# First attention: gate diagonals and the maxima's score products in 64x64 tiles, the even and the difference bias side by side

### What is the reference?

```python
buckets = _relative_position_bucket(N, N)
pos_bias = jnp.transpose(rel_embed[buckets], (2, 0, 1))
...
gate_out = gate_a * (gate_b * gru_const - 1.0) + 2.0
gated_bias = gate_out * pos_bias[None]
scores = jnp.einsum('bhid,bhjd->bhij', q, k) * scale + gated_bias
attn = jax.nn.softmax(scores, axis=-1)
out = jnp.einsum('bhij,bhjd->bhid', attn, v)
```

### What does the change do?

A diagonal of 128 gates is now kept as two 64x64 diagonals in each half of the partitions, so that a 64-row product makes 64 rows of the bias: partitions 64 to 127 carry the table of the even keys, partitions 0 to 63 that of the odd less the even ones. For this GpSimd writes the gates twice, two transfers a sequence swap halves of them across the partitions, and the tables are stored as rows of pairs. Each product of a maxima unit, the two biases and the two score products, becomes two products with 64 output rows at tile positions (rows 0 or 64, columns 0 or 64). The next unit's difference bias is issued ahead of the wait for the even bank, and the differences ahead of the even scores. The diff, cut:

```diff
+HALF = P // 2
+PAIRS = (RELW - 1) // 2
+NEAR_PAIRS = (NEAR + HALF) // 2
...
-    skew = (dram("skew_bf16", (H, STRIP * RELW), BF16), dram("skew", (H, STRIP * RELW), F32))
+    skew = (dram("skew_bf16", (2, H, 2, STRIP * PAIRS), BF16), dram("skew", (H, STRIP * RELW), F32))
...
-            gall = first.enter_context(nc.sbuf_tensor("gall", [P, B, NT, H], F32))
+            gall = first.enter_context(nc.sbuf_tensor("gall", [P, B, 2, NT, H], F32))
...
-            tabsb = first.enter_context(nc.sbuf_tensor("tabsb", [P, H, NEAR + 2], BF16))
+            tabsb = first.enter_context(nc.sbuf_tensor("tabsb", [P, H, NEAR_PAIRS], BF16))
...
-        dst, landed, columns = ((tabsb, bf16_tables_in[hg], NEAR + 1), (tabs, f32_tables_in[hg], NEAR))[way]
-        skewed = skew[way][heads, 0:STRIP * (RELW - 1)].rearrange("h (r w) -> r h w", w=RELW - 1)
+        if way == 0:
+            for first in range(0, P, 2 * STRIP):
+                for parity in range(2):
+                    rows = skew[0][first // HALF, heads, parity, 0:STRIP * (PAIRS - 1)]
+                    begin = (OFFSET - first - (HALF if first < HALF else 0)) // 2 - parity
+                    sp.dma_start(tabsb[first + parity:first + 2 * STRIP:2, heads, :],
+                                 rows.rearrange("h (r w) -> r h w", w=PAIRS - 1)[:, :, begin:begin + NEAR_PAIRS]
+                                 ).then_inc(bf16_tables_in[hg], 16)
+            return
...
+                    for kind, rows in enumerate((row_differences, row_evens)):
+                        for parity, row in enumerate(rows):
+                            strip = skew[0][kind, :, parity].rearrange("h (r w) -> h r w", w=PAIRS)
+                            sp.dma_start(strip, row[:].unsqueeze(1).to_broadcast([H, STRIP, PAIRS])).then_inc(s_strip, 16)
...
+                def swap_gates(b):
+                    sp.wait_ge(s_gp, GATE * (b + 1))
+                    sp.dma_start(gall[HALF:, b, 0], gall[0:HALF, b, 0]).then_inc(s_swapped, 16)
+                    sp.dma_start(gall[0:HALF, b, 1], gall[HALF:, b, 1]).then_inc(s_swapped, 16)
...
-                    pool.tensor_copy(gall[:, b], z[:, 3]).then_inc(s_gp, 1)
+                    pool.tensor_copy(gall[:, b], z[:, 3].unsqueeze(1).to_broadcast([P, 2, NT, H])).then_inc(s_gp, 1)
...
-                    for parity, row in enumerate(row_pairs):
-                        last = row_plain[:, parity:RELW - 1 + parity].rearrange("h (c k) -> h c k", k=2)
-                        place = row[:, parity:RELW - 1 + parity].rearrange("h (c k) -> h c k", k=2)
-                        v.tensor_tensor(place[:, :, 1], last[:, :, 1], last[:, :, 0], ALU.subtract).then_inc(s_pairs, 1)
+                    for parity, row in enumerate(row_differences):
+                        pairs = row_plain[:, parity:RELW - 1 + parity].rearrange("h (c k) -> h c k", k=2)
+                        v.tensor_tensor(row[:], pairs[:, :, 1], pairs[:, :, 0], ALU.subtract).then_inc(s_pairs, 1)
...
-                    gate = gall[:, b, t, hg * G:(hg + 1) * G].unsqueeze(2).to_broadcast([P, G, P])
-                    pool.tensor_tensor(DGB[:, t], ident[:].unsqueeze(1).to_broadcast([P, G, P]), gate,
+                    gate = gall[:, b, :, t, hg * G:(hg + 1) * G].rearrange("p k g -> p g k").unsqueeze(3).to_broadcast([P, G, 2, HALF])
+                    pool.tensor_tensor(DGB[:, t].rearrange("p g (k c) -> p g k c", k=2),
+                                       ident_half[:].unsqueeze(1).unsqueeze(1).to_broadcast([P, G, 2, HALF]), gate,
                                        ALU.mult).then_inc(s_dgb, 1)
...
+                    pool.tensor_tensor(ident_half[:], ident[:, 0:HALF], ident[:, HALF:], ALU.add).then_inc(s_blank, 1)
...
+                def row_tile(bank, lo, hi, rows, weights, moving, opens):
+
+                    for half in range(2):
+                        out = slice(half * HALF, (half + 1) * HALF)
+                        x = pe.matmul(bank[out, lo:hi], weights[:, out], moving[half], start=opens, stop=True,
+                                      tile_position=(rows, half * HALF), skip_group_check=True)
+                    return x
+
+
                 def bias(bank, i, g, hg, odd):
 
                     c0, c1 = max(0, P * i - BEFORE), min(N, P * (i + 1) + BEFORE)
-                    at = c0 - P * i + BEFORE
-                    head = hg * G + g
-                    pe.matmul(bank[:, c0 // 2:c1 // 2], DGB[:, i, g, :], tabsb[:, head, at + odd:at + c1 - c0:2],
-                              start=True, stop=True, skip_group_check=True)
+                    rows = 0 if odd else HALF
+                    row = slice(rows, rows + HALF)
+                    table = tabsb[row, hg * G + g, :]
+                    moving = []
+                    for half in range(2):
+                        at = (c0 - P * i + BEFORE + (HALF if half == 0 else 0)) // 2
+                        moving.append(table[:, at:at + (c1 - c0) // 2])
+                    row_tile(bank, c0 // 2, c1 // 2, rows, DGB[row, i, g, :], moving, True)
 
 
                 def difference_bias(n, hg, u):
@@ -1555,30 +1592,29 @@
 
                     i, (g,), *_ = todo_m[u]
                     at = n % SETS
-                    pe.matmul(pair_banks(n, u)[1], QA[at][0:EVEN_ROW, g, i * P:(i + 1) * P],
-                              DA[at][:, g, :], start=False, stop=True,
-                              skip_group_check=True).then_inc(s_diff, 1)
+                    row_tile(pair_banks(n, u)[1], 0, N // 2, 0, QA[at][0:EVEN_ROW, g, i * P:(i + 1) * P],
+                             [DA[at][:, g, :]] * 2, False).then_inc(s_diff, 1)
 
 
                 def pair_scores(n, hg, u):
 
                     i, (g,), *_ = todo_m[u]
+                    at = n % SETS
+                    even = pair_banks(n, u)[0]
+                    if u + 1 < MU:
+                        difference_bias(n, hg, u + 1)
                     if done_before(n, u) > -MAX_0:
                         pe.wait_ge(s_max, MAX_0 + done_before(n, u))
-                    at = n % SETS
-                    even = pair_banks(n, u)[0]
                     bias(even, i, g, hg, 0)
                     if u + 1 < MU:
-                        difference_bias(n, hg, u + 1)
+                        differences(n, u + 1)
                     split = min(N, P * (i + 1) + BEFORE)
                     for c0, c1, rows in ((0, split, WIDE_SH_ROW), (split, N, K_FAR)):
                         if c0 < c1:
-                            x = pe.matmul(even[:, c0 // 2:c1 // 2], QA[at][EVEN_ROW:rows, g, i * P:(i + 1) * P],
-                                          KA[at][EVEN_ROW:rows, g, c0:c1:2], start=False, stop=True, skip_group_check=True)
+                            x = row_tile(even, c0 // 2, c1 // 2, EVEN_ROW, QA[at][EVEN_ROW:rows, g, i * P:(i + 1) * P],
+                                         [KA[at][EVEN_ROW:rows, g, c0:c1:2]] * 2, False)
                     x.then_inc(s_max_mm, 1)
-                    if u + 1 < MU:
-                        differences(n, u + 1)
-                    elif 0 < n < last - 1:
+                    if u + 1 == MU and 0 < n < last - 1:
                         first_differences(n + 1, (hg + 1) % HG)
```

More of the change, by code:

```diff
@@ L291, in load_table @@
         heads = slice(hg * G, (hg + 1) * G)
-        dst, landed, columns = ((tabsb, bf16_tables_in[hg], NEAR + 1), (tabs, f32_tables_in[hg], NEAR))[way]
-        skewed = skew[way][heads, 0:STRIP * (RELW - 1)].rearrange("h (r w) -> r h w", w=RELW - 1)
+        if way == 0:
[7 more added lines that the diff above has]
+            return
+        skewed = skew[1][heads, 0:STRIP * (RELW - 1)].rearrange("h (r w) -> r h w", w=RELW - 1)
         for first in range(0, P, STRIP):
-            sp.dma_start(dst[first:first + STRIP, heads, 0:columns],
-                         skewed[:, :, OFFSET - first:OFFSET - first + columns]).then_inc(landed, 16)
+            sp.dma_start(tabs[first:first + STRIP, heads, :],
+                         skewed[:, :, OFFSET - first:OFFSET - first + NEAR]).then_inc(f32_tables_in[hg], 16)
     with nc.cleanup_on_exit(), ExitStack() as ctx:
@@ L310, in front_a @@
         onehot = sb("onehot", [BUCKETS, 2, RELW], F32)
-        row_plain = sb("row_plain", [H, RELW], F32)
-        row_pairs = [sb(f"row_pairs{n}", [H, RELW], BF16) for n in range(2)]
+        row_evens = [sb(f"row_evens{n}", [H, PAIRS], BF16) for n in range(2)]
+        row_differences = [sb(f"row_differences{n}", [H, PAIRS], BF16) for n in range(2)]
         row_f32 = sb("row_f32", [H, RELW], F32)
@@ L320, in front_a @@
         wscale = sb("wscale", [P, 2, KE], F32)
-        wround = sb("wround", [P, 2, KE, E], F32)
+        wround = sb("wround", [P, KE, E], F32)
         wquant = sb("wquant", [P, KE, E], BF16)
@@ L344, in front_a @@
         zero = rest[0:6 * H, 0]
+        row_plain = rest[0:H, 1, 0:RELW]
         gexp = sb("gexp", [P, NT, 2, H], F32)
@@ L412, in front_a @@
         s_cut = sem("low_part")
```

(35 more changed lines are left out.)

### Where does the old version spend its time?

The page is one execution under the profiler, slowest core; times in us unless marked ns, Lnnn a source line. Parts: engine busy times, 40 slices in busy tenths (PEclk is TensorE's granted clock), DMA queues, the critical chain, the costliest instruction groups (busy, mean ns, idle before and its releaser), DMA issues. The chain is left out here.

```text
span 1020.9 us, 19920 instructions; the slowest of 8 cores (1009.9 to 1020.9 us)
## 1 busy us (share of the span) xinstructions
PE 873.6 (86%) x7356; PEld 367.0 (36%) x7356; DVE 738.1 (72%) x1652; ACT 641.9 (63%) x817; POOL 450.2 (44%) x470
## 2 busy tenths in 40 slices
PE   3974979999999999999988466686999999999862
PEld 1552223333333333333322353332444444442441
DVE  4645678888887878787854696658877788773186
ACT  2345569998989898989877123332666656666511
POOL 7235747676767766676667300145111121222100
PEclk9877579999999999999999878575999999998976
DMA  7288845493836272632140510532234313302021
GB/s 169 30 245 207 145 80 102 85 146 91 129 91 124 50 126 47 111 67 55 43 99 3 175 42 0 135 64 87 35 52 116 69 24 53 53 15 60 13 86 42
DMA packets 69376, 85.84 MB, mean 84 GB/s; under 512 B 22802, under 2 KB 42178, under 8 KB 69055
## 3 DMA queue, kind: packets, MB, share of 16 engines
q1 hardware_dynamic: 65119, 80.89, 38.8%
q10 hardware_dynamic: 3664, 3.41, 1.2%
q0 software_dynamic: 496, 0.26, 0.1%
HBM read 61.62 MB, written 21.77 MB: 82 GB/s over the span
## 5 line engine op out<-in xcount | busy, mean ns | idle before, releaser
L1291 POOL TENSOR_TENSOR Anear<-Agates,tabs 128x484 f32<-128x484 f32 (+2 forms) x256 | 240.9, 943 | 137.0 <-DVE Asc L1462 133.8
L1357 ACT ACTIVATE Aprob<-Asc 128x1024 f32<-128x1024 f32 x256 | 260.9, 1020 | 13.1 <-DVE Asc L1462 11.7
L1462 DVE TENSOR_TENSOR Asc<-Asc,Anear 128x484 f32<-128x484 f32 (+2 forms) x256 | 155.8, 608 | 85.0 <-PE Asc L1531 81.0
L1392 DVE TENSOR_REDUCE Cmx<-Cmp 128x1 f32<-128x512 f32 (+3 forms) x276 | 173.5, 659 | 46.1 <-PE Cmp L1609 31.5
L1357 ACT ACTIVATE Cprob<-Csc 128x1024 f32<-128x1024 f32 (+4 forms) x176 | 150.1, 870 | 84.8 <-PE Csc L1523 84.4
L1334 ACT ACTIVATE Aabove<-Amp 128x512 f32<-128x512 f32 x230 | 137.5, 598 | 52.1 <-PE Amp L1558 31.6
L1652 PE MATMUL Aop<-Aprob,values 128*17 128x256 f32 x2048 | 159.7, 385 | 6.7 <-ACT Aprob L1357 6.0
L1388 DVE CUSTOM_DVE_ANT_0 Aabove<-Amp,Aabove 128x512 f32<-128x512 f32 x230 | 157.3, 684 | 6.8 <-PE Amp L1576 4.8
L1263 POOL TENSOR_SCALAR_AFFINE_SELECT Cprob<-Cprob 128x512 f32<-128x512 f32 x64 | 40.8, 637 | 205.3 <-ACT Cprob L1357 205.2
L1541 PE MATMUL Amp<-tabsb,item 128*128 128x242 bf16 (+2 forms) x460 | 87.9, 265 | 16.9 <-POOL item L1271 14.0
L1531 PE MATMUL Asc<-AQA,AKA 115*128 115x512 bf16 (+9 forms) x440 | 97.5, 325 | 2.3 <-ACT Aprob L1357 2.0
(11 more groups left out here) (263 smaller groups left out, 1221.3 us busy)
## 6 DMA issues: line engine op xcount, KB each, us to landing
Agates<-gate SPq DMA_DIRECT2D x16, 1024.0 KB, 8.3
AQA<-q SPq DMA_DIRECT2D x35, 128.0 KB
o<-group_out SPq DMA_DIRECT2D x64, 64.0 KB, 2.1
item<-o SPq DMA_DIRECT2D x4, 1024.0 KB, 5.1
tabs<-skew SPq DMA_DIRECT2D x32, 121.0 KB, 6.1
AKA<-k SPq DMA_DIRECT2D x30, 128.0 KB
CQA<-q SPq DMA_DIRECT2D x30, 128.0 KB
q<-parts SPq DMA_DIRECT2D x4, 768.0 KB, 8.3
```

The source lines that it names most:

```text
L1291: pool.tensor_tensor(near[:, u % 2, 0:hi - lo], gates[:, g, lo:hi], tabs[:, hg * G + g, place], ALU.mult).then_inc(s_prod, 1)
L1357: act.activation(prob[:, j % 2, heads[0]:heads[-1] + 1, lo:], score_view(u, heads, lo), ACT.Exp).then_inc(s_exp, 1)
L1392: vec.reduce_max(mx[:, n % 2, lo // BANK, heads[0]:heads[-1] + 1, i], max_bank(n, u)[:, 0:len(heads) * (hi - lo)].rearrange("p (g c) -> p ...
L1462: vec.tensor_tensor(sc[:, u % 2, lo:hi], sc[:, u % 2, lo:hi], near[:, u % 2, 0:hi - lo], ALU.add).then_inc(s_near, 1)
```

### How long did it take before?

| what | before |
|---|---|
| median time | 1019.6 us |
| the profiled execution's own time | 1022.68 us |
| its span on the slowest core | 1020.9 us |
| spans of the 8 cores | 1009.9 to 1020.9 us |
| TensorE busy | 873.6 us (86%) |
| VectorE busy | 738.1 us (72%) |
| ScalarE busy | 641.9 us (63%) |
| GpSimd busy | 450.2 us (44%) |

### Did it help?

The kernel now needs 1.1% less time.

| what | before | after |
|---|---|---|
| median time | 1020.1 us | 1009.4 us |
| the profiled execution's own time | 1022.7 us | 1009.4 us |
| spans of the 8 cores | 1009.9 to 1020.9 us | 996.4 to 1007.7 us |
| TensorE busy, matmuls | 873.6 us, 7356 | 846.1 us, 8572 |

The ratio is 0.9892, with an interval of 0.9879 to 0.9905: about 11 us less. Of the five executions on either side, two before (1068.9 and 1105.3 us) and one after (1067.0 us) fell in a slower state of the chip; the medians include them, the ratio does not. The profiled execution of before lay 2.5 us above its median, so the two profiles differ by more than the medians do.

What follows compares the result with a forecast made beforehand. The prediction took TensorE to set the pace of the first attention, busy 59.54 of 60 us; 14 us from the steady part and 6 from the opening made 20 us less, 1000 us, range 985 to 1022.

Steps and rivals of the forecast that it cites:

- One bias pass of 0.10 us goes: First attention, each round: the two biases become overlapping 64x64 tiles, saving about 0.10 us; 218 steady units make 22 us.
- the pause between biases and products: TensorE's round in the first attention: this pause was to move ahead of the biases; no size of its own.
- Splitting the score products of the maxima into column halves costs little: Maxima units: the two products already overlap on separate rows inside 0.33 us, so splitting their columns should cost little.
- The way in which the kernel would have become slower: Maxima units: column halves don't overlap, 512-column products stream twice, about 0.2 us more a unit, 1060 us; slower by over 2%: 0.13.
- A third of the steady part's 22 us goes to ScalarE's floor and to waits, 14 us stay: Steady part of the first attention: ScalarE's 1.5 us floor and waits between engines take a third of 22 us, leaving 14.
- The opening gives 6 us (38 units of 0.17 us): Opening of the first attention: at clock 0.58 the saved pass is 0.17 us, and 38 units give 6 us.
- The tables' stores and the gate swap lie off the path: Stores of the tables and swap of gate halves: claimed to lie off the first attention's path; no cost was counted.

### Why was the prediction near on the steady part and counted too much gain on the rest?

The forecast was 20 us less, 1000 us; measured were 11 less, 1009.4 us. That is 1.1%, while the forecast gave its highest chance, 0.45, to a gain of over 2%. The main cause of the gain is the one forecast: two bias products that ran one after the other on the whole array now run side by side in four 64x64 tiles, which took a round of TensorE (one score tile, one unit of the row maxima, the value sums of an earlier tile) from 1.665 to 1.604 us on core 0. With the tiles alone, in the old order of products, the kernel took 1008.9 us and the stretch from first to last exponential 404.8 us, against 402.9 for the whole change and 415.4 before; with the new order alone, on the old tiles, it took 412.2, and the time could not be told from that of before.

**One bias pass of 0.10 us goes.** Held. From the start of the scores to the start of the score products a round took 0.764 us (0.472 + 0.292) and takes 0.668 (0.539 + 0.129): 0.096 less. The forecast also had the pause between biases and products move ahead of the biases, and it did: the way from biases to products shrank by 0.163 us, and the way from scores to biases grew by 0.067. The Trainium skill, on the page TensorEngine Tiling (Array Packing), section Tiling Modes, says that a change of the tiling mode drains TensorE, while a change of tile within a mode does not; the trace agrees, with the 0.067 us of pause now where full-array scores are followed by 64x64 tiles.

**Splitting the score products of the maxima into column halves costs little.** Held: from these products to the value sums it was 0.343 us and is 0.363, and the growth goes away (0.345) in a kernel that leaves 128 of the 1024 columns out of every exponential from the second group of heads on, which makes each 0.107 us shorter. So it is a wait for ScalarE and not the split. The way in which the kernel would have become slower, each product streaming twice, did not come about.

**A third of the steady part's 22 us goes to ScalarE's floor and to waits, 14 us stay.** Nearly right: 12.5 us were measured from first to last exponential. The share was near: of the 0.096 us, 0.061 stayed in the round. Its cause was right only in part: ScalarE took 0.02 us, and 0.015 us on this core lay between value sums and scores, where the cores differ by as much. The new waits are seen where TensorE waits from 220 to 460 us (total us, times, longest); core 0 before, then after:

```profile
PEld Aop L1652 <- ACT Aprob L1357: 24.1, 99, 0.4
...
PEld Amp L1541 <- DVE Amx L1388: 14.5, 67, 0.5
...
PEld Aop L1652 <- issue: 8.6, 38, 0.2
```

```profile
PEld Aop L1688 <- ACT Aprob L1381: 21.6, 76, 0.4
PEld Aop L1688 <- issue: 16.3, 67, 1.8
PEld Amp L1564 <- ACT Aabove L1358: 11.6, 28, 0.4
PEld Amp L1564 <- DVE Amx L1412: 4.6, 13, 0.5
```

The wait for VectorE's maxima shrank by 9.9 us, as a bias now runs ahead of it, and 11.6 us of waiting for ScalarE's positive parts came up. Ahead of the value sums (Aop) the list puts less down to the exponentials than before, and more to "issue", where it sees no wait; that the 0.02 us there hang on ScalarE is shown by the shorter exponentials and not by this list. Those exponentials shortened the steady part by 4 to 5 us only (the kernel took 1003.8 us), so ScalarE is near, but not the bound.

**The opening gives 6 us (38 units of 0.17 us).** Mis-sized: 4.0 us as the mean of the cores, from the first bias product to the first exponential. The forecast took the clock of core 6 for all cores, and TensorE for the pace of the whole opening. Core 6 before (columns: stretch in us, its length, the busy us of TensorE, its weight loads, VectorE, ScalarE and GpSimd, then the granted clock, the DMA share and GB/s):

```profile
102.00:107.00 5.00, 5.00 (x28) 1.31 (x26) 3.46 (x11) 3.21 (x6) 5.00 (x6) 0.50 0.96 192
...
117.00:122.00 5.00, 5.00 (x25) 1.17 (x23) 3.39 (x10) 2.91 (x5) 1.89 (x2) 0.50 1.08 193
```

On cores 5 and 6 the half clock lasted some 26 us from the first bias product, on the other six 9 to 12 us. So the opening shrank by 6.9 us on these two, and by only 2.4 to 3.4 us on the six; the forecast's 6 us is near what came on the core that it was read from. After the change the 32 maxima of the first group took 24.0 us on all eight cores (between the starts of the first and the last), where they had taken 30.0 us on cores 5 and 6 and 25.4 to 26.4 on the others. What sets this common pace is seen in the maxima on VectorE, one for each unit, core 0 before, at half clock and later:

```profile
104.99 0.69 DVE L1388 CUSTOM_DVE_ANT_0 Aabove<-Amp,Aabove 128x512 f32<-128x512 f32 x1 [0.32 <-PE Amp L1576]
...
106.01 0.69 DVE L1388 CUSTOM_DVE_ANT_0 Aabove<-Asc,Aabove 128x512 f32<-128x512 f32 x1 [0.32 <-PE Asc L1576]
...
112.80 0.69 DVE L1388 CUSTOM_DVE_ANT_0 Aabove<-Amp,Aabove 128x512 f32<-128x512 f32 x1
...
113.57 0.69 DVE L1388 CUSTOM_DVE_ANT_0 Aabove<-Asc,Aabove 128x512 f32<-128x512 f32 x1
...
120.82 0.69 DVE L1388 CUSTOM_DVE_ANT_0 Aabove<-Asc,Aabove 128x512 f32<-128x512 f32 x1 [0.42 <-PE Amp L1576]
...
121.44 0.69 DVE L1388 CUSTOM_DVE_ANT_0 Aabove<-Aop,Aabove 128x512 f32<-128x512 f32 x1
...
122.36 0.69 DVE L1388 CUSTOM_DVE_ANT_0 Aabove<-Amp,Aabove 128x512 f32<-128x512 f32 x1 [0.22 <-PE Asc L1576]
```

and after the change:

```profile
111.37 0.69 DVE L1412 CUSTOM_DVE_ANT_0 Aabove<-Amp,Aabove 128x512 f32<-128x512 f32 x1 [0.22 <-ACT Aabove L1358]
...
111.99 0.69 DVE L1412 CUSTOM_DVE_ANT_0 Aabove<-Asc,Aabove 128x512 f32<-128x512 f32 x1
...
112.90 0.69 DVE L1412 CUSTOM_DVE_ANT_0 Aabove<-Asc,Aabove 128x512 f32<-128x512 f32 x1 [0.22 <-ACT Aabove L1358]
```

Before, a unit took 1.02 us at first, waiting for TensorE, but 0.77 us from 112 us on, and two units took 1.54 us from 120 us on. After, two take 1.53 us from the first part on, waiting for ScalarE's positive parts: the pair of VectorE and ScalarE sets that pace, and a shorter pass on TensorE cannot go below it.

**The tables' stores and the gate swap lie off the path.** For the stores this step failed, at least in part. They stand in SyncE's one queue ahead of the loads of the first group. Where the table is stored with four stores, the load of the scales behind them went out at 46.9 to 49.3 us as the mean of the cores, in four kernels; with half of the stores, or the old ones, at 42.5 to 44.4, in four others. The attention's first product came 2.9 us later in the one pair of profiles, and 1.4 us later by the mean over those four and four, whose ranges overlap. With half of the stores (the even bias left out) the kernel took 1005.9 us, without the swap 1006.4, without both 1006.8: some 3 us less than the 1009.4 of the whole change, but with intervals that overlap, and not additive. All executions of the first two lie below 1007.6, the shortest of the whole change. The swap is not shown to delay the start: with whole stores the first product came at 101.6 us without it, and at 101.5, 101.8 and 104.6 us in three kernels with it. That the loads behind the doubled stores go out later is shown; how much of the final time this costs, and why the time falls without the swap too, stays open.

The sum by the traces is -12.5 - 4.0 + 2.9 + 0.7 (the rest of the kernel), which before rounding is -12.8 us, the change of the mean span, from 1015.5 to 1002.7. The 10.7 us of the medians are a little less, as the profiled execution of before was 2.5 us above its median.

### What carries over to other kernels?

Products with no more than 64 rows of contraction can be worth putting into four 64x64 tiles of TensorE even with different moving data in each: two passes became one here, at 0.096 us a round, and ten matmuls a unit in place of five cost nothing that could be seen. Before the sum is written, look at which engine comes next in each stretch; of the 0.096 us a round of the steady part kept 0.061, and a unit of the opening gained nothing where VectorE and ScalarE held it at 0.77 us. Look at several cores too: the clock that the forecast read on one core held for two of eight. And a new layout is paid for where it is written: follow the queue that stores it down to the first load that waits behind it.

### What was not expected of the hardware?

The granted clock of TensorE moved with the change. Core 0, before and after (columns as for core 6 above):

```profile
104.00:109.00 5.00, 5.00 (x25) 1.17 (x23) 3.46 (x10) 2.98 (x5) 4.94 (x4) 0.50 1.08 154
...
119.00:124.00 5.00, 4.38 (x32) 1.55 (x29) 4.06 (x13) 3.78 (x7) 2.03 (x2) 1.00 0.58 140
```

```profile
105.00:110.00 5.00, 4.33 (x75) 2.15 (x70) 4.12 (x15) 3.97 (x8) 4.94 (x4) 0.96 1.06 134
110.00:115.00 5.00, 4.15 (x72) 1.89 (x62) 4.35 (x13) 3.89 (x7) 4.86 (x3) 1.00 1.08 141
115.00:120.00 5.00, 4.27 (x58) 1.70 (x58) 3.99 (x13) 3.58 (x6) 4.88 (x5) 0.91 0.62 125
120.00:125.00 5.00, 4.76 (x46) 1.60 (x46) 4.33 (x15) 3.79 (x7) 2.12 (x2) 0.50 0.71 175
```

At 105 us the changed kernel already ran at full clock, 2.4 GHz, where the one before was at half, 1.2 GHz, and at 120 us it was the other way round: from 105 to 120 us TensorE had been busy 4.15 to 4.33 us of every 5, and then the clock was at its lower level. The units kept their 1.53 us for two through it, as VectorE and ScalarE set their pace. The early rise goes with the tiles: in the profiles of the whole change and of the tiles in the old order, the clock reached its higher level 3 to 5 us after the first bias product on all eight cores; before, it took 9 to 26 us, and with the new order on the old products 9 to 16 us. Why the cores of one execution differ so much is not shown.

The other thing is how long a small store waits behind large ones. After the change four stores of 154 KB from 16 partitions were issued within 10 us, and a store of 1 KB behind them was waited for until 42 to 46 us on four cores and 54 to 56 on the other four. Most of that wait is not due to the doubled stores: with half of them it still lasted until 36 to 38 us and 47 to 49 us. Why four cores come later than the other four in every kernel is not shown.
